# A closer first guess for the kept quarter of each score row, a search over 8 scores in place of 16, and biases and residuals added by VectorE

## The edit

The score rows are read once more by ScalarE, which sums the signs of the scores less the guess; VectorE moves the guess by that sum times a step and the row's spread, and the copies are made less this closer guess. The search then looks at the nearest 8 alone, with no strike and no second maximum. The biases of query, key and gate are added by VectorE as it takes the products out of PSUM, and no longer by a product on TensorE; the value bias is carried once into the output bias, and the residual of the feed-forward into its weights, by adding the identity. VectorE takes the output, the cross value and the feed-forward product from PSUM and adds to each what GpSimd has prepared or a bias. The temperature product works on token sums. Banks and the order of each engine's work are set anew; of the orders the diff shows the beginning of ScalarE's steady body and all of VectorE's.

```diff
-WINDOW = 16
+WINDOW = 8
+STEP = 1.0 / (2 * 0.695 * 117)
...
-            def out_minus_x(b, t, p):
+            def x_less(b, p):
                 pool.wait_ge(s_res, at(b, 16, 16))
-                pool.wait_ge(s_o, at(b, NT, t + 1))
+                if b == 0:
+                    pool.wait_ge(s_bo, 1)
+                    pool.wait_ge(s_empty, FILLED)
+                if b > 1:
+                    pool.wait_ge(s_out, at(b - 2, 16, 16))
                 carry()
-                pool.tensor_tensor(ys[p][:, t], ys[p][:, t], x_res[:, t], ALU.subtract).then_inc(s_or, 1)
...
-            def add_x1(b, t, p):
-                pool.wait_ge(s_xv, at(b, NT, t + 1))
-                pool.tensor_tensor(ys[p][:, t], ys[p][:, t], x1[:, t], ALU.add).then_inc(s_xa, 1)
...
-            def add_x2(b, t, p):
-                pool.wait_ge(s_f, at(b, NT, t + 1))
-                pool.tensor_tensor(ys[p][:, t], ys[p][:, t], x2[:, t], ALU.add).then_inc(s_fr, 1)
+                for t in range(NT):
+                    pool.tensor_tensor(ys[p][:, t], x_res[:, t], bo_t[:], ALU.subtract).then_inc(s_xl, 1)
...
+            def x1_more(b, p):
+                if b == 0:
+                    pool.wait_ge(s_late, 16 * (NLATE + NW))
+                for t in range(NT):
+                    pool.wait_ge(s_x1, at(b, NT, t + 1))
+                    pool.tensor_tensor(ys[p][:, t], x1[:, t], bvx_t[:], ALU.add).then_inc(s_xm, 1)
...
-            def take_query(b, t):
+            def square_query(b, t):
                 if t:
                     act.wait_ge(s_ssq, at(b, NT, t))
                 if older(b):
                     act.wait_ge(s_mo, at(b - 1, 1, 1))
-                    act.wait_ge(s_qt_f, at(b - 1, NT, t + 1))
-                act.wait_ge(s_q_f, at(b, NT, t + 1))
-                act.activation(sq[:, 0], W[BANK_Q[t]][:], ACT.Square).then_inc(s_sqq, 1)
-                act.activation(qk[:, t, 0:D], W[BANK_Q[t]][:], ACT.Copy).then_inc(s_qc, 1)
-
-            def take_key(b, t):
+                act.wait_ge(s_qc, at(b, NT, t + 1))
+                act.activation(sq[:, 0], qk[:, t, 0:D], ACT.Square).then_inc(s_sqq, 1)
+
+            def square_key(b, t):
                 if t:
                     act.wait_ge(s_ssk, at(b, NT, t))
                 if older(b):
                     act.wait_ge(s_mo, at(b - 1, 1, 1))
-                    act.wait_ge(s_kt_f, at(b - 1, NT, t + 1))
-                act.wait_ge(s_k_f, at(b, NT, t + 1))
-                act.activation(sq[:, 1], W[BANK_K[t]][:], ACT.Square).then_inc(s_sqk, 1)
-                act.activation(qk[:, t, D:2 * D], W[BANK_K[t]][:], ACT.Copy).then_inc(s_kc, 1)
+                act.wait_ge(s_kc, at(b, NT, t + 1))
+                act.activation(sq[:, 1], qk[:, t, D:2 * D], ACT.Square).then_inc(s_sqk, 1)
 
             def take_gate(b, t, p):
-                act.wait_ge(s_g_f, at(b, NT, t + 1))
-                act.activation(gate_t[:, p, t], W[BANK_G[t]][:], ACT.Tanh, scale=0.5).then_inc(s_g, 1)
+                act.wait_ge(s_gb, at(b, NT, t + 1))
+                act.activation(gate_t[:, p, t], gate_t[:, p, t], ACT.Tanh, scale=0.5).then_inc(s_g, 1)
 
...
+            def guess_signs(b, s, h):
+                t, gp = divmod(s, 2)
+                act.wait_ge(s_gs, at(b, 1, 1))
+                if s >= 2:
+                    act.wait_ge(s_rf, at(b, NS, s - 1))
+                elif older(b):
+                    act.wait_ge(s_rf, at(b - 1, NS, NS + s - 1))
+                if s:
+                    act.wait_ge(s_sg, at(b, NS * NH, NH * (s - 1) + h + 1))
+                elif older(b):
+                    act.wait_ge(s_sg, at(b - 1, NS * NH, NH * (NS - 1) + h + 1))
+                act.wait_ge(s_sc_f, at(b, NS, s + 1))
+                for j in range(HQ):
+                    n = (gp * NH + h) * HQ + j
+                    last = act.activation(unread[:, h, j], score_ps[:, j, h], ACT.Sign, bias=neg_guess[:, t, n:n + 1],
+                                          accum_out=first_sum[:, s % 2, h * HQ + j:h * HQ + j + 1])
+                last.then_inc(s_s1, 1)
...
             def copy_scores(b, s, h):
-                t, gp = divmod(s, 2)
-                if s == 0 and h == 0:
-                    act.wait_ge(s_gs, at(b, 1, 1))
+                act.wait_ge(s_rf, at(b, NS, s + 1))
                 if s >= 2:
                     act.wait_ge(s_inv, at(b, NS, s - 1))
                 elif older(b):
                     act.wait_ge(s_inv, at(b - 1, NS, NS + s - 1))
-                act.wait_ge(s_sc_f, at(b, NS, s + 1))
                 for j in range(HQ):
-                    n = (gp * NH + h) * HQ + j
+                    n = h * HQ + j
                     last = act.activation(scores[:, s % 2, h, j], score_ps[:, j, h], ACT.Identity,
-                                          bias=neg_guess[:, t, n:n + 1])
+                                          bias=neg_closer[:, s % 2, n:n + 1])
                 last.then_inc(s_sc, 1)
 
...
             def signs(b, s, h):
-                if s:
-                    act.wait_ge(s_se, at(b, NS * NH, NH * (s - 1) + h + 1))
+                if s >= 2:
+                    act.wait_ge(s_bad, at(b, NS, s - 1))
                 elif older(b):
-                    act.wait_ge(s_se, at(b - 1, NS * NH, NH * (NS - 1) + h + 1))
+                    act.wait_ge(s_bad, at(b - 1, NS, NS + s - 1))
                 act.wait_ge(s_sc, at(b, NS * NH, NH * s + h + 1))
                 for j in range(HQ):
                     n = h * HQ + j
-                    last = act.activation(near[:, h, j], scores[:, s % 2, h, j], ACT.Sign,
+                    last = act.activation(unread[:, h, j], scores[:, s % 2, h, j], ACT.Sign,
                                           accum_out=sign_sum[:, s % 2, n:n + 1])
...
-            def take_out(b, t, p):
-                act.wait_ge(s_x3, at(b, NT, t + 1))
-                act.wait_ge(s_o_f, at(b, NT, t + 1))
-                act.activation(ys[p][:, t], W[BANK_O[t]][:], ACT.Copy).then_inc(s_o, 1)
...
-            def take_cross_value(b, t, p):
-                act.wait_ge(s_xv_f, at(b, NT, t + 1))
-                act.activation(ys[p][:, t], W[BANK_XV[t]][:], ACT.Copy).then_inc(s_xv, 1)
...
-            def take_ffn(b, t, p):
-                act.wait_ge(s_f_f, at(b, NT, t + 1))
-                act.activation(ys[p][:, t], W[BANK_F[t]][:], ACT.Copy).then_inc(s_f, 1)
...
-            def add_bias(dst, n):
-                g, a = n
-                return pe.matmul(dst, own_rows[:, g], bias_rows[:, a], start=False, stop=True)
...
-            def project(dst, src, w, bias, t, kts=KD, first=False):
+            def project(dst, src, w, t, kts=KD):
                 for kt in range(kts):
-                    pe.matmul(dst, src[:, kt, t * P:t * P + P], w[:, kt], start=kt == 0, stop=False)
-                if first:
-                    pe.wait_ge(s_bias, 1)
-                return add_bias(dst, bias)
+                    mm = pe.matmul(dst, src[:, kt, t * P:t * P + P], w[:, kt], start=kt == 0, stop=kt == kts - 1)
+                return mm
 
...
             def temp(b):
 
-                if isinstance(b, int) and b == 0:
-                    pe.wait_ge(s_wide, KD)
-                pe.wait_ge(s_xt, at(b, NT, NT))
-                for kt in range(KD):
-                    mm = pe.matmul(W[BANK_TMP][:, 0:S], wt_wide[:, kt], xT[:, kt], start=kt == 0, stop=kt == KD - 1)
-                mm.then_inc(s_tmp_f, 1)
+                pe.wait_ge(s_ts, at(b, 1, 1))
...
+            def add_identity():
+                for kt in range(KD):
+                    own = f_sum[:, kt * D + kt * P:kt * D + kt * P + P]
+                    dve.wait_ge(s_fused, 2 * (NW - 1) + kt // NT + 1)
+                    dve.tensor_tensor(own, own, ident[:], ALU.add).then_inc(s_fused, 1)
...
+            def finish_out_bias():
+                dve.wait_ge(s_empty, CARRIED)
+                dve.tensor_tensor(bo_t[:], bo_t[:], bo_more, ALU.add).then_inc(s_bo, 1)
...
+            def token_sums(b):
+                if isinstance(b, int) and b == 0:
+                    dve.wait_ge(s_temp, 32)
+                else:
+                    dve.wait_ge(s_tmp_f, at(b - 1, 1, 1))
+                dve.wait_ge(s_xt, at(b, NT, NT))
+                step.wait(step.mark(dve.tensor_reduce(token_sum[:], xT[:], AX.X, ALU.add)))
+                dve.tensor_tensor(token_sum[:], token_sum[:], wt_cols[:], ALU.mult).then_inc(s_ts, 1)
+
+            def take_query(b, t):
+                if isinstance(b, int) and b == 0:
+                    dve.wait_ge(s_small, 16 * NFRONT)
+                else:
+                    dve.wait_ge(s_qt_f, at(b - 1, NT, t + 1))
+                    dve.wait_ge(s_qu, at(b - 1, NT, t + 1))
+                dve.wait_ge(s_q_f, at(b, NT, t + 1))
+                dve.tensor_tensor(qk[:, t, 0:D], W[BANK_Q[t]][:], bq_t[:], ALU.add).then_inc(s_qc, 1)
+
+            def take_key(b, t):
+                if isinstance(b, int) and b == 0:
```

(239 more changed lines are left out.)

2346 lines of the change are left out of this document (1482 added, 864 removed).

## The program it belongs to

```python
q = heads(x @ Wq + bq); k = heads(x @ Wk + bk); v = heads(x @ Wv + bv)      # 16 heads of 32
qn = q / max(norm(q), 1e-12); kn = k / max(norm(k), 1e-12)
temp = sigmoid(x.mean(axis=1) @ Wt + bt) + 0.5
scores = qn @ kn.T / temp                                                    # 256 x 256 a head
vals, idx = top_k(scores, 256 // 4); w = softmax(vals)                       # 0 elsewhere
out = (attn @ v) @ Wo + bo
gate = sigmoid(x @ Wg + bg)
x1 = layernorm(x + gate * out + (1 - gate) * x)
q = x1 @ xWq + xbq; k = ctx @ xWk + xbk; v = ctx @ xWv + xbv
x2 = layernorm(x1 + softmax(q @ k.T) @ v)
y = layernorm(x2 + einsum('k,kod,bsd->bso', weights, W[ids], x2) + einsum('k,ko->o', weights, b[ids]))
```

## The kernel as it stood

| | before |
|---|---|
| median time | 3165.19 us |
| the profiled execution, its time | 3160.47 us |
| the profiled execution, its span | 3158.5 us |
| mean granted TensorE clock | 0.959 |
| busy: TensorE, VectorE, ScalarE, GpSimd | 2744.3, 2731.7, 2112.8, 1577.7 us |
| temperature product on TensorE (L1197) | 256 products of 392 ns, busy 63.8 us |
| doubtful heads: 104 maxima of 427 ns and 104 strikes of 409 ns | 44.5 + 42.5 us, 13 heads |
| the five threshold operations on 128 columns (VectorE L1846, L1850, L1852, L1851, L1857) | 57.0 + 54.9 + 47.1 + 36.6 + 36.4 us |

### Profiler output for the unedited kernel

The page is one execution under the profiler, slowest core; times in us unless marked ns, Lnnn a source line. Parts: engine busy times, 40 slices in busy tenths (PEclk is TensorE's granted clock), DMA queues, the critical chain, the costliest instruction groups (busy, mean ns, idle before and its releaser), DMA issues. The chain is left out here.

```text
span 3158.5 us, 58635 instructions
## 1 busy us (share of the span) xinstructions
PE 2744.3 (87%) x15992; PEld 1589.0 (50%) x16154; DVE 2731.7 (86%) x10121; ACT 2112.8 (67%) x5970; POOL 1577.7 (50%) x2284
## 2 busy tenths in 40 slices
PE   6799999989899789998998999999998998889745
PEld 4455555545455445554554555555554554545433
DVE  4889989888898899988988898999988898889881
ACT  3577777766677557776776777777767776667641
POOL 3355555545455344554544555555545455545422
PEclk8899999999999889998999999999999999999977
DMA  6000000000000000000000000000000000000000
GB/s 229 8 18 25 25 22 25 19 11 25 25 25 22 5 24 25 25 22 5 25 25 25 25 21 25 13 17 25 25 25 22 25 19 12 25 25 15 11 11 14
DMA packets 43674, 80.04 MB, mean 25 GB/s; under 512 B 3914, under 2 KB 12106, under 8 KB 43186
## 3 DMA queue, kind: packets, MB, share of 16 engines
q1 hardware_dynamic: 41682, 69.18, 6.7%
q0 software_dynamic: 1504, 5.77, 0.5%
HBM read 58.16 MB, written 16.78 MB: 24 GB/s over the span
## 5 line engine op out<-in xcount | busy, mean ns | idle before, releaser
L523 POOL TENSOR_SCALAR probs<-probs,kept_inv 128x256 f32<-128x256 f32 x1024 | 473.0, 481 | 585.4 <-DVE kept_inv L1910 585.4
L789 ACT ACTIVATE scores<-score_ps,neg_guess 128x256 f32<-128x256 f32 x1024 | 395.9, 476 | 226.2 <-DVE kept_inv L1910 191.3
L1872 DVE SCALAR_TENSOR_TENSOR probs<-scores,threshold,probs 128x256 f32<-128x256 f32 x1011 | 433.2, 492 | 121.7 <-ACT unsure_n L815 63.8
L824 ACT ACTIVATE probsT<-work_ps 128x512 f32<-128x512 f32 x512 | 292.9, 598 | 182.5 <-PE work_ps L1122 180.7
L809 ACT ACTIVATE near<-scores 128x256 f32<-128x256 f32 x1024 | 410.9, 411 | 4.3 <-DVE nearest L1839 1.2
L1835 DVE MATCH_REPLACE8 near<-nearest,near 128x256 f32<-128x256 f32 x1024 | 407.2, 408 | 0.0
L1122 PE MATMUL work_ps<-ident,probs 128*128 128x128 f32 x2072 | 320.2, 289 | 87.5 <-POOL probs L523 38.6
L1831 DVE MAX8 nearest<-near 128x8 f32<-128x256 f32 x1024 | 358.4, 412 | 9.8 <-DVE near L1823 8.5
L1839 DVE MAX8 nearest<-near 128x8 f32<-128x256 f32 x1024 | 357.2, 411 | 0.0
L490 POOL TENSOR_TENSOR inv_norm<-sumsq,minus_half 128x32 f32<-128x32 f32 x64 | 351.0, 5485 | 5.3
L1122 PEld LDWEIGHTS work_ps<-ident,probs 128*128 128x128 f32 x2072 | 237.0, 146 | 174.9 <-issue 77.4
(11 more groups left out here) (174 smaller groups left out, 5269.5 us busy)
## 6 DMA issues: line engine op xcount, KB each, us to landing
x_in<-in_x_dram SPq DMA_DIRECT2D x32, 512.0 KB, 3.7
x_res<-in_x_dram SPq DMA_DIRECT2D x32, 512.0 KB, 3.7
out_dram<-rows SPq DMA_DIRECT2D x32, 512.0 KB, 3.0
c_sb<-in_ctx_dram SPq DMA_DIRECT2D x32, 256.0 KB, 2.6
rows<-in_L_ffn_W_dram SPq DMA_DIRECT2D x8, 512.0 KB, 5.4
gate_t<-in_L_ffn_W_dram SPq DMA_DIRECT2D x3, 512.0 KB, 3.9
v_sb<-in_L_ffn_W_dram SPq DMA_DIRECT2D x3, 512.0 KB, 4.7
w_q<-in_L_attn_Wq_dram POOLq DMA_DIRECT2D x1, 1024.0 KB, 8.7
```

The costliest lines, as they stand in the source:

```text
L523: pool.tensor_scalar(probs[:, s % 2, h, j], probs[:, s % 2, h, j], kept_inv[:, s % 2, n:n + 1], 1.0, ALU.mult, ALU.mult).then_inc(s_pr, 1)
L789: last = act.activation(scores[:, s % 2, h, j], score_ps[:, j, h], ACT.Identity, bias=neg_guess[:, t, n:n + 1])
L824: act.activation(probsT[:, h, 2 * a:2 * a + 2], W[BANK_TP[s][2 * h + a]][:].rearrange("p (h k n) -> p h k n", h=2, k=NT), ACT.Copy).then_i ...
L1872: step.mark(dve.scalar_tensor_tensor(out=probs[:, r, h, j], in0=scores[:, r, h, j], scalar=threshold[:, r, k:k + 1], in1=probs[:, r, h, j] ...
```

## Expected

The prediction took ScalarE, with TensorE, as the limit at about 2,610 us, down from 2,744 us; about 320 us of span above it gave 2,930 us, range 2,820 to 3,070 us.

## Timing with the edit

The kernel now needs 4.7% more time.

The changed kernel takes 3312.97 us (median of 4, 3308.95 to 3315.74), the kernel before 3163.36 us (median of 4): a ratio of 1.047, 95% interval 1.0445 to 1.0492. It is 4.7% slower.

What follows compares the result with a forecast made beforehand.

Steps and rivals of the forecast that it cites:

- The count of doubtful heads: Repair of doubtful heads on VectorE: no extra heads in the likely case; 60 more only in the way to a slower kernel.
- its strongest way to a slower kernel: Search of eight scores misses the cut more often: 60 more doubtful heads, none hidden, about 3,370 us; chance of slower 0.06.
- The price of a doubtful head: Repair of a doubtful head: 8 rounds of 0.93 us, 7.4 us a head.
- TensorE's load: TensorE's busy time: from about 2,740 to about 2,575 us, losing bias products and most of the 64 us temperature product.
- the bias products: Products on TensorE that add biases: their removal takes 108.4 us off its busy time.
- VectorE's load: VectorE's busy time: falls by 570 us to about 2,160 us, little of which reaches the end.
- The six additions: VectorE's six additions from PSUM per tile: 6 x 64 x 0.677 = 260 us more.
- The token sums and the closer guess: New VectorE work for token sums and the closer guess: by estimate 85 us more.
- ScalarE's load: ScalarE's busy time: from 2,113 to about 2,610 us, becoming the limit with TensorE; five evictions leaving it save 192 us.
- the second sign pass: ScalarE's 1,024 more sign passes, each 476 ns for the PSUM read plus 197 ns for the sum: 689 us.
- The end: Whole span: about 320 us above the busiest engine, where the old span was 414 us above, giving 2,930 us.
- a milder miss: Longer chain signs, closer guess, copy, signs holds the only score buffer: idle stays 414 us or more, 3,030 to 3,080 us.

## Afterwards

### Why the kernel got slower, and where the prediction failed

The main cause is the number of doubtful heads, those in which some row's cut is not among the scores that the search looks at. Such a head is repaired by 8 rounds of maximum and strike on VectorE. The kernel before had 13 of them, the changed one 34. With the repairs taken out of both, the kernel before took 3006.57 us and the changed one 2943.85 us. So the repairs cost 155 us before and 369 us after: 214 us more, against 63 us that the rest of the change gained, which makes the 150 us by which it is slower. Batch by batch, the traces with and without repairs agree: a batch with one doubtful head is 11.5 us longer, with two 21.4 us, with three 31.3 us, and one with none isn't longer. A second test leaves every instruction as it is and changes the step of the correction from 1/(2 x 0.695 x 117) to 1/(2 x 0.695 x 100): 110 heads became doubtful and the time was 4138.38 us in one execution, 10.9 us for each head, the same price as with 34.

The prediction was 2930 us, between 2820 and 3070, with a chance of 0.06 for slower. It missed by 383 us, and two steps made that. The 21 doubtful heads that it put at nothing are about 229 us, at 10.9 us each. The rest is in the gain: with 13 doubtful heads as before, the changed kernel would by estimate take 2944 + 13 x 10.9 = 3085 us, still faster than before, but 155 us above the forecast and above its range. That the kernel without any repair came out at 2943.85 us, near 2930, is chance, since the forecast was for one with its old repairs. Point by point:

**The count of doubtful heads.** The forecast added nothing for them in its likely case and left a larger count to a rival, its strongest way to a slower kernel. This is the step that failed, and it alone turned the sign. The rival was named with the right mechanism, 60 more heads and 3370 us, and given almost no weight, though nothing in the profile said how often 8 scores around a corrected guess would miss. Its 3370 us is near the measured time by errors against each other: it had 60 more heads at 7.4 us, 444 us, where 21 more at 10.9 us came to about 229 us, on top of a kernel 155 us slower than the forecast had it. The guess did get closer: with the search over 16 put back into the changed kernel, 2 heads were doubtful, not 13. Halving the window took more than that: 34. Putting the window back was no way out, since with the strikes and second maxima back the changed kernel took 3673.26 us in one execution.

**The price of a doubtful head.** The forecast took 8 x 0.93 = 7.4 us, the rounds' own time. Measured: 12.0 us a head before, 10.9 us after. The trace of the changed kernel accounts for it on VectorE: 252 us in rounds, 80 us of waits between maximum and strike and ahead of the selection after them, 39 us before the branch's first operation and 21 us before the first ordinary selection behind the branch, together 392 us or 11.5 us a head. Nearly all of it reaches the end, 369 us. A batch with three doubtful heads was 112.3 us long where the same batch without repairs, and a batch without a doubtful head, took 83.7 us; TensorE's busy time was the same within about 3 us, and it sat waiting for 30.3 us in one piece for a VectorE operation that stood behind the repairs. Its granted clock was lower as well, a mean of 0.86 in that stretch (between 2.4 GHz, 1.0, and 1.2 GHz, 0.5) against 0.92 in the batch without a doubtful head and 1.00 in the same batch with the repairs taken out. What the clock alone costs was not measured. An average of VectorE's load (79%) doesn't show this: a burst on an engine that others wait for in a fixed order is not absorbed by its idle time elsewhere.

On the branch itself the Trainium skill, Runtime: NRT & Kernel Launch, section Instruction fetch mechanics, says that a taken branch to a page that isn't in the fetch window stalls the engine until the page is there. The trace fits this: 37.9 us without any wait on another engine ahead of the first operation of the repair branch, entered 30 times, 1.3 us each and up to 2.6 us. That it was the fetch which took this time is not shown.

**TensorE's load.** The forecast was 2,575 us; without repairs it was 2590.9 us (2729.5 in the kernel before). That is close by two errors against each other. The forecast took off 108.4 us for the bias products, which were the 286 of 448 that the trace had recorded; with all of them recorded they are busy for 170.0 us. But they do not weigh that much: with a bf16 product of the same shape put ahead of each of the 448 projections, TensorE was busy for 51 us more and the changed kernel without repairs took 37 us longer, a fifth of the 176.2 us that these products are busy by themselves.

**VectorE's load.** The forecast said 570 us less; without repairs it fell by 254 us (2631.7 to 2377.9). The six additions came out as priced, 0.69 us each. The token sums and the closer guess, put at 85 us, are busy for 130 us. What was missed besides: operations that were left as they were took longer in their new places. The exclusive or that turns the scores went from a mean of 371 to 473 ns (its median stayed, 348 and 349 ns), the closing operation of the closer guess took 483 ns in the mean with a median of 167, and the scaling of the cross weights went from 341 to 672 ns. The forecast also subtracted the busy times of groups, which overlap at their ends: without repairs the groups' sum fell by 330 us and the engine's busy time by 254 us.

**ScalarE's load.** The forecast priced the second sign pass at 673 ns for one, 689 us. Taking the pass out freed 427 us, or 477 us with the 50 us of the small copies that took its place, as ScalarE's instructions overlap: their records in the changed kernel sum to 3269 us where the engine was busy for 2395 us. So ScalarE was not the limit that the forecast made it, 2,395 us and not 2,610. The pass still mattered: without it the changed kernel without repairs took 2879.21 us, 65 us less, as much as the rest of the change gained; VectorE was busy for 93 us less in that run, so the 65 us are not ScalarE's alone.

**The end.** The forecast took the span as the busiest engine plus 320 us, less than the 414 us of before. Measured: 661 us with the repairs. Without repairs it was 361 us above TensorE's busy time, where the kernel before had 277 us: idle time grew and didn't shrink. This is the second step that failed; the longer chain had been named as a milder miss, with 3,030 to 3,080 us, and the estimate with the old 13 heads, 3085 us, comes out close to that. TensorE's wait for a step's doubts, the last link of the longer chain, rose from 8.5 to 45.0 us in 1000 us of the run. Filling and draining were longer too, by 20 us to the end of the fourth batch and 15 us in the last two. The mean granted clock was 0.955, against 0.980 in the kernel before without repairs. What sets the remaining length isn't one engine: 176 us of products on TensorE cost 37 us, and 427 us less on ScalarE give back 65 us. Which link of the chain would give most if shortened was not tried.

### What to carry to other kernels

Where a fast path has a rare, slow repair, price the change by the number of repairs as well as by the instructions: count on the real inputs how often the new fast path misses (such a count gave 20 heads here where the chip had 34, so it can be low), and take the price of a miss from the trace as the time by which a stretch with one is longer than the same stretch without it, not as the repair's busy time. The same stretch matters: the last batch but one took 131.1 us here with three doubtful heads and 102.3 us with the repairs taken out, so that only 28.8 us of its length were the heads'. When work is moved from one engine to others, ask which wait is at the end of each step; a second pass over the same data lengthens the chain even where its engine has room. A sum of busy times by group overstates an engine whose instructions overlap, so take the page's total for what an engine can give back.

### What the runs showed of the hardware that I had not expected

VectorE's exclusive or on 128 x 256 words takes 349 ns in the median, and in the changed kernel up to 2002 ns (instances of this line: duration ns min/median/max):

```profile
L2441 DVE TENSOR_SCALAR near<-scores,flip x1024: 333/349/2002, 96.1 to 3221.9; 128x256 int32<-128x256 int32 x171
```

In the kernel before:

```profile
L1823 DVE TENSOR_SCALAR near<-scores,flip x1024: 304/348/568, 76.3 to 3064.4; 128x256 int32<-128x256 int32 x171
```

The 288 of the 1024 that took over 499 ns all ran beside a GpSimd operation, as did 412 of the others; of the 324 that ran beside none, none took so long. Before it was 115 of 1024. The longest began 0.26 us after a GpSimd multiplication of 128 x 1024 and ended 0.15 us behind it. Together they were 127 us above the median (24 us before). The Trainium skill, SBUF — State Buffer, section SBUF: two separate sides, states that VectorE and GpSimd share a port and that contention happens there; the trace agrees, with these durations.

The accumulated sum of an activation costs less than its own record says: the pass of 1024 activations of 493 ns, each with a read of 227 ns, gave back 427 us of busy time when 256 copies of 4 columns, busy for 50 us, stood in its place. That makes 477 us for the pass, 466 ns for one, which is about what the activations alone are busy for (473.0 us).
